# A transformer block on eight cores: one program block for attention and feed-forward, and another order of work at the second norm

**Trace summary.** One profiled execution on the slowest core, in us unless ns is written; L12 is line 12 of the kernel. 1 busy time (PEld: TensorE's weight loads), 2 busy tenths in 40 slices (PEclk: granted clock), 3 DMA queues, 4 the chain that ended last, 5 costly groups with the idle time before them and its releaser, 6 DMA issues. The chain is left out here.

```text
span 358.1 us, 5758 instructions; the slowest of 8 cores (355.0 to 358.1 us)
## 1 busy us (share of the span) xinstructions
PE 321.8 (90%) x1843; PEld 264.2 (74%) x1843; DVE 289.2 (81%) x758; ACT 219.2 (61%) x464; POOL 137.0 (38%) x88
## 2 busy tenths in 40 slices
PE   0369998997699899999999999999898899999995
PEld 0347887874498688788888888887686678888883
DVE  1699987667477999889978899878868588898984
ACT  1656055644994777876788678798766437654310
POOL 0009973485200278572573518465674000000000
PEclk9998999999999999999999999999989898899999
DMA  6999077533002932802054223423213049643001
GB/s 155 330 352 327 10 234 209 198 120 117 0 2 76 272 119 73 256 14 77 4 198 126 117 68 134 153 92 130 78 57 117 2 135 297 221 167 121 3 1 59
DMA packets 9966, 46.71 MB, mean 130 GB/s; under 512 B 976, under 2 KB 2512, under 8 KB 5968
## 3 DMA queue, kind: packets, MB, share of 16 engines
q1 hardware_dynamic: 8784, 42.15, 35.6%
q10 hardware_dynamic: 1152, 4.19, 3.7%
HBM read 45.82 MB, written 0.52 MB: 129 GB/s over the span
## 5 line engine op out<-in xcount | busy, mean ns | idle before, releaser
L141 POOL TENSOR_TENSOR w_lo<-w_raw,w_hi 128x1024 fp32r<-128x1024 f32 (+1 forms) x34 | 77.7, 2309 | 38.6 <-ACT w_hi L129 38.6
L852 ACT ACTIVATE prob<-prob,negmax 128x256 f32<-128x256 f32 (+1 forms) x60 | 33.4, 562 | 14.6 <-DVE negmax L1523 14.6
L129 ACT ACTIVATE w_hi<-w_raw 128x1024 fp32r<-128x1024 f32 (+1 forms) x38 | 36.8, 1015 | 0.0
L939 PE MATMUL side<-w_hi,hT_hi 128*128 128x512 f32 (+2 forms) x128 | 35.2, 398 | 1.0 <-DVE k_lo L1398 0.9
L1523 DVE CUSTOM_DVE_ANT_0 prob<-ps_s,mask_sb 128x256 f32<-128x256 f32 (+1 forms) x60 | 27.1, 487 | 10.8 <-PE ps_s L1128 10.4
L571 POOL TENSOR_TENSOR k_tok<-rope_parts 128x512 f32<-128x512 f32 (+1 forms) x12 | 15.2, 1263 | 49.6 <-DVE rope_parts L1294 49.6
L939 PE MATMUL side<-w_lo,hT_hi 128*128 128x512 f32 (+2 forms) x128 | 32.4, 374 | 0.0
L939 PE MATMUL side<-w_hi,hT_lo 128*128 128x512 f32 (+2 forms) x128 | 32.3, 374 | 0.0
L811 ACT ACTIVATE pt_hi<-ps_p 128x512 fp32r<-128x512 f32 (+2 forms) x44 | 21.4, 523 | 16.1 <-PE ps_p L1148 16.1
L939 PEld LDWEIGHTS side<-w_lo,hT_hi 128*128 128x128 f32 x128 | 23.5, 189 | 4.0
L939 PEld LDWEIGHTS side<-w_hi,hT_lo 128*128 128x128 f32 x128 | 23.4, 188 | 4.0
(11 more groups left out here) (299 smaller groups left out, 875.7 us busy)
## 6 DMA issues: line engine op xcount, KB each, us to landing
w_raw<-wo SPq DMA_DIRECT2D x4, 1024.0 KB, 4.7
w_raw<-wq SPq DMA_DIRECT2D x3, 1024.0 KB, 5.8
w_raw<-wk SPq DMA_DIRECT2D x3, 1024.0 KB, 14.3
x_raw<-x_turned SPq DMA_DIRECT2D x3, 1024.0 KB, 12.8
xg<-x_groups SPq DMA_DIRECT2D x3, 1024.0 KB, 7.1
w_raw<-wv SPq DMA_DIRECT2D x3, 1024.0 KB, 5.6
w_late_raw<-wd SPq DMA_DIRECT2D x3, 1024.0 KB, 6.6
w_mod<-wmod_first SPq DMA_DIRECT2D x4, 512.0 KB, 10.7
```

Of the source, the lines that this page charges most:

```text
L129: self.nc.scalar.activation(self.parts(u)[0][:, part, 0:n], raw[:, part, 0:n], ACT.Copy).then_inc(self.hi_done, 1)
L141: self.nc.gpsimd.tensor_tensor(self.parts(u)[1][:, part, 0:n], self.raw_place(u)[0][:, part, 0:n], f32(self.parts(u)[0][:, part, 0:n]), AL ...
L852: nc.scalar.activation(row, row, ACT.Exp, bias=negmax[:, c:c + 1], scale=-1.0, accum_out=den[:, c:c + 1]).then_inc(exped, 1)
L939: last = nc.tensor.matmul(out, left[a][:, c, left_cols], right[b][:, c, right_cols], start=(n == 0), stop=(not more and n == 3 * n_chunks ...
```

**Starting point.**

| what | value |
|---|---|
| median of 3 runs | 360.83 us |
| the profiled execution: its time | 359.87 us |
| its span on the slowest core, core 6 | 358.1 us |
| spans of the eight cores | 355.0 to 358.1 us |
| TensorE busy | 321.8 us (90%) |
| VectorE busy | 289.2 us (81%) |
| ScalarE busy | 219.2 us (61%) |
| GpSimd busy | 137.0 us (38%) |
| mean granted TensorE clock, core 6 | 0.976 of full speed |

**Computes.**

```python
mod = (_silu(L0_c) @ L0_wmod).reshape(L0_c.shape[0], 6, 1, -1)
sa, ca, ga, sb, cb, gb = (mod[:, 0], mod[:, 1], mod[:, 2], mod[:, 3], mod[:, 4], mod[:, 5])
h = _layernorm(x, axis=-1) * (1 + ca) + sa
x = x + ga * _L0_attn_ref(h, L0_attn_Wq, L0_attn_Wk, L0_attn_Wv, L0_attn_Wo, L0_attn_bo)
h = _layernorm(x, axis=-1) * (1 + cb) + sb
x = x + gb * _L0_ffn_ref(h, L0_ffn_w_gate, L0_ffn_w_up, L0_ffn_w_down)
```

**Patch.** It opens one block around both stages (at the bottom of the diff), so the meeting of all engines between them goes; semaphores take its place where tiles are handed over. Tile 0's turned row block stays in its bank: `ps_p[0]` is kept as `first_turned` and becomes `ps_t[0]`. ScalarE makes the high parts from PSUM by eight small operations per tile: four scale and shift a piece of 128 columns into the fp32r high part, and four scale and shift the same piece in place in PSUM; VectorE subtracts in one operation of 512 columns from there. VectorE's four scalings per tile and ScalarE's plain roundings go. TensorE waits for the high parts only before a product of chunk 0, and for the low parts ahead of its third pass; it turns tile 1 after 8 matmuls of the up product, not 4. ScalarE's list is reordered: the halves of u1 come on either side of the square root, and the residual copies after the eight operations. VectorE subtracts tile 0's high part between the first two operations of tile 1's residual, and splits g1 ahead of tile 1's low part, not after it. The diff, without what changes only its indentation:

```diff
-        banks = {i: (hold if i == last_bank else keep).enter_context(nc.psum_tensor(f"side{i}", [P, 512], F32))
-                 for i in (last_bank, *(i for i in range(SIDE_BANKS) if i != last_bank))}
-        last_sums = banks[last_bank]
+        last_sums = hold.enter_context(nc.psum_tensor(f"side{last_bank}", [P, 512], F32))
+        first_turned = hold.enter_context(nc.psum_tensor("ps_p0", [P, 512], F32))
+        banks = {i: last_sums if i == last_bank else keep.enter_context(nc.psum_tensor(f"side{i}", [P, 512], F32)) for i in range(SIDE_BANKS)}
...
-        ps_p = [keep.enter_context(nc.psum_tensor(f"ps_p{i}", [P, 512], F32)) for i in range(2)]
+        ps_p = [first_turned, keep.enter_context(nc.psum_tensor("ps_p1", [P, 512], F32))]
...
-        n_full = turn[:, 0, 0, :].rearrange("p (c n) -> p c n", c=HC)
+        first_high, first_full = [hold.enter_context(nc.semaphore(s)) for s in ("first_high", "first_full")]
...
-        with nc.Block() as block:
...
                 last_high(1)
+            act.wait_ge(n_turned, 1)
+            for c in range(HC):
+                scale, shift = [modc[:, j * HC + c:j * HC + c + 1] for j in (4, 3)]
+                nc.scalar.activation(ffn_hi[:, c, 0:P], ps_p[0][:, c * P:(c + 1) * P], ACT.Identity, bias=shift, scale=scale).then_inc(first_high, 1)
+            for c in range(HC):
+                scale, shift = [modc[:, j * HC + c:j * HC + c + 1] for j in (4, 3)]
+                nc.scalar.activation(ps_p[0][:, c * P:(c + 1) * P], ps_p[0][:, c * P:(c + 1) * P], ACT.Identity, bias=shift, scale=scale).then_inc(first_full, 1)
                 act.wait_ge(n_step, 3)
                 nc.scalar.activation(x1[:, 0, :], ps_p[1][:, :], ACT.Copy)
-                for part in (slice(0, 2), slice(2, 4)):
-                    act.wait_ge(n_step, 3 + part.stop // 2)
-                    nc.scalar.activation(ffn_hi[:, part, 0:P], n_full[:, part, :], ACT.Copy).then_inc(n_std, 1)
...
                 last_low(1)
-                dve.wait_ge(n_turned, 1)
-                dve.wait_ge(rope_done, len(ROPED))
-                for c in range(HC):
-                    scale, shift = [modc[:, j * HC + c:j * HC + c + 1] for j in (4, 3)]
-                    done = nc.vector.tensor_scalar(n_full[:, c, :], ps_p[0][:, c * P:(c + 1) * P], scale, shift, ALU.mult, ALU.add)
-                    if c % 2 == 1:
-                        done.then_inc(n_step, 1)
-                for part in (slice(0, 2), slice(2, 4)):
-                    dve.wait_ge(n_std, 1 + part.stop // 2)
-                    nc.vector.tensor_tensor(ffn_lo[:, part, 0:P], n_full[:, part, :], f32(ffn_hi[:, part, 0:P]), ALU.subtract).then_inc(n_step, 1)
...
-        ps_d = [last_sums, bank("ps_d1")]
         ps_g = [bank(f"ps_g{t}") for t in range(OWN)]
         ps_u = [bank(f"ps_u{t}") for t in range(OWN)]
-        ps_t = [bank(f"ps_t{t}") for t in range(OWN)]
+        ps_d = [last_sums, bank("ps_d1")]
+        ps_t = [first_turned, bank("ps_t1")]
...
-        n_full = h[:, 1, 0:HC // OWN, :].rearrange("p a (b n) -> p (a b) n", n=P)
...
-        with nc.Block() as block:
             @block.sync
             def _(sp):
+            sp.wait_ge(last_sum_done, 1)
                 w.load(sp, "d0")
                 for u in LOADED_LATE:
                     w.load(sp, u)
...
-                def split(step):
+            def split(step, halves=(0, 1)):
 
                     for u in LATE.get(step, []):
                         if step < 0:
-                            w.high(act, u)
+                        w.high(act, u, None, halves)
                         else:
                             kind, n = STEPS[step]
                             w.high(act, u, ({"g": g_done, "u": u_done, "d": down_done}[kind], OWN * (n + 1)))
 
+            split(-1, (0,))
                 act.wait_ge(n_step, 2)
                 nc.scalar.activation(std[:, :], mv[:, 1:2], ACT.Sqrt, bias=eps[:, 0:1]).then_inc(n_std, 1)
+            split(-1, (1,))
+            act.wait_ge(n_turned, 1)
+            for c in range(HC):
+                scale, shift = [modc[:, j * HC + c:j * HC + c + 1] for j in (4, 3)]
+                nc.scalar.activation(hT_hi[:, c, second], ps_t[1][:, c * P:(c + 1) * P], ACT.Identity, bias=shift, scale=scale).then_inc(n_high, 1)
+            for c in range(HC):
+                scale, shift = [modc[:, j * HC + c:j * HC + c + 1] for j in (4, 3)]
+                nc.scalar.activation(ps_t[1][:, c * P:(c + 1) * P], ps_t[1][:, c * P:(c + 1) * P], ACT.Identity, bias=shift, scale=scale).then_inc(n_full, 1)
                 act.wait_ge(n_step, 3)
                 nc.scalar.activation(x1[:, 1, :], ps_d[0][:, :], ACT.Copy).then_inc(x_copied, 1)
-                split(-1)
                 for step, (kind, n) in enumerate(STEPS):
                     if kind == "g":
...
-                        if n == 0:
-                            act.wait_ge(n_scaled, 1)
-                            nc.scalar.activation(hT_hi[:, :, second], n_full, ACT.Copy).then_inc(n_high, 1)
                         silus(n, 0)
...
-                TURN_SECOND_AT = 4
+            TURN_SECOND_AT = 8
 
...
                     name = f"{kind}{n}"
                     w.wait_split(pe, name)
                     hi, lo = w.parts(name)
                     for t in tiles:
-                        if n == 0 and t == 1:
-                            pe.wait_ge(n_low, 1)
+                    if n == 0:
+                        pe.wait_ge((first_high, n_high)[t], HC)
...
                         for a, b in ((hT_hi, hi), (hT_hi, lo), (hT_lo, hi)):
+                        if n == 0 and a is hT_lo:
+                            pe.wait_ge(n_low, t + 1)
                             for c in range(HC):
                                 if between and k == TURN_SECOND_AT:
                                     between()
...
                 dve.wait_ge(last_sum_done, 1)
                 nc.vector.tensor_tensor(ps_d[0][:, :], ps_d[0][:, :], gates[:, 0, :], ALU.mult).then_inc(z_done, 1)
+            dve.wait_ge(first_full, HC)
+            nc.vector.tensor_tensor(hT_lo[:, :, 0:P], ps_t[0][:, :].rearrange("p (c n) -> p c n", c=HC), f32(hT_hi[:, :, 0:P]), ALU.subtract).then_inc(n_low, 1)
                 dve.wait_ge(z_done, 1)
+            dve.wait_ge(z_step, 2 * OWN)
                 nc.vector.tensor_tensor(ps_d[0][:, :], ps_d[0][:, :], x1[:, 1, :], ALU.add).then_inc(x_done, 1)
                 dve.wait_ge(x_done, 1)
...
                 nc.vector.tensor_scalar(y[:, 1, :], ps_d[0][:, :], mv[:, 0:1], rstd[:, 0:1], ALU.subtract, ALU.mult).then_inc(n_step, 1)
-                dve.wait_ge(n_turned, 1)
-                for c in range(HC):
-                    scale, shift = [modc[:, j * HC + c:j * HC + c + 1] for j in (4, 3)]
-                    done = nc.vector.tensor_scalar(n_full[:, c, :], ps_t[1][:, c * P:(c + 1) * P], scale, shift, ALU.mult, ALU.add)
-                done.then_inc(n_scaled, 1)
-                dve.wait_ge(n_high, 1)
-                nc.vector.tensor_tensor(hT_lo[:, :, second], n_full, f32(hT_hi[:, :, second]), ALU.subtract).then_inc(n_low, 1)
                 w.low_on_vector(dve, "g1")
+            dve.wait_ge(n_full, HC)
+            nc.vector.tensor_tensor(hT_lo[:, :, second], ps_t[1][:, :].rearrange("p (c n) -> p c n", c=HC), f32(hT_hi[:, :, second]), ALU.subtract).then_inc(n_low, 1)
                 members(0, 0)
                 select(0)
                 split(-1)
...
-        x1, yacc, gates, ffn_hi, ffn_lo, eps, last_sums, last_sum_done = stage_attention(nc, ctx, wmod, wmod_first, x_groups, x_turned, c_rep, rope_first, rope_rest, masks, bo_rep, w, modc, ident, own)
-        stage_ffn(nc, w, x1, yacc, gates, modc, ffn_hi, ffn_lo, eps, last_sums, last_sum_done, ident, out)
+        with nc.Block() as block:
+            x1, yacc, gates, ffn_hi, ffn_lo, eps, last_sums, last_sum_done, first_turned, first_high, first_full, z_step = stage_attention(nc, block, ctx, wmod, wmod_first, x_groups, x_turned, c_rep, rope_first, rope_rest, masks, bo_rep, w, modc, ident, own)
+            stage_ffn(nc, block, w, x1, yacc, gates, modc, ffn_hi, ffn_lo, eps, last_sums, last_sum_done, first_turned, first_high, first_full, z_step, ident, out)
```

More of the change, by code:

```diff
@@ L738, in _ @@
-                for i in range(GT - NORMED_BESIDE):
-                    nc.scalar.activation(xg_tile(0, i), xg_tile(0, i), ACT.Identity, bias=offset[:, i:i + 1], scale=rstd[:, i:i + 1]).then_inc(xn_done, 1)
-                turned_high(0)
-                turned_high(1)
-                w.high(act, "G")
-                turned_high(2)
-                turned_high(3)
-                w.high(act, "Q0")
-                joint_high()
-                side(("H", 0))
-                side(("H", 1))
@@ new lines, in g_sums @@
+            def g_sums():
+                dve.wait_ge(g_copied, 1)
+                for hd in range(2):
+                    rows, others = slice(hd * D, hd * D + D), slice(D - hd * D, 2 * D - hd * D)
```

(29 more changed lines are left out.)

2367 lines of the change are left out of this document (1173 added, 1194 removed).

**After the run.** About level: a run takes 0.45% less time than it did.

The changed kernel takes 359.73 us (median of 7 runs), the kernel before 361.14 us beside it (7 runs). The ratio is 0.9955, with a 95% interval of 0.9937 to 0.9973: 1.6 us less, between 1.0 and 2.3. Where the two intervals overlap the gain is 1.0 to 1.4 us.

What follows compares the result with a forecast made beforehand. It took VectorE's first `members` as the point that sets the end. On core 6 this moved from T + 12.25 to T + 11.32, and the same 0.93 us off 360.83 gave 359.9 us, range 358.3 to 361.3.

Steps and rivals of the forecast that it cites:

- T: Moment the last attention matmul ends on a core, from which steps are counted; 277.03 us on core 6 before.
- the add: VectorE's residual add of tile 1, forecast about 2.2 us after T, behind a subtraction and a wait for ScalarE.
- the turn: TensorE's turn of tile 1 after its norm, forecast at T + 5.25, 1.42 us sooner than core 6 before.
- `members`: VectorE's first such operation, taken to set the end; forecast at T + 11.32, 0.93 us sooner than core 6.
- The operation I had to bound: ScalarE's 128-column scale and shift with SBUF operands, not in the trace; forecast 458 ns, 0.36 us apart.
- The meeting's time is paid back: In VectorE's tile 1 norm, the 1.40 us saved was forecast to go to 0.70 subtraction and 0.73 waiting.
- the likeliest case: The forecast itself, chance 0.53: `members` 0.93 us sooner, slowest core near 357.2, median 359.9 us.
- a clock that falls behind T: Sign of a wrong prediction; a granted clock of 1.00 was forecast in the 3 us behind T on all cores.
- The slower rival: Clock falls all the same during tile 0's gate and up product; 362.5 us, deciding from 1.65 us delay; chance 0.10.
- no row shows VectorE waiting for a load, so I count nothing: Loads of d0 and later, issued 4 to 5 us sooner on the sync engine, were given no gain.
- Only where the clock fell: Rival: where a core without a fall sets the time, nothing won, 0.19 us lost, 361.0 us; chance 0.27.
- TensorE's 2.5 us reach the end: Rival: VectorE's chain has unseen slack, so TensorE's earlier end of the first chunk counts; 358.3 us; chance 0.10.

Runs made afterwards that it cites:

- before_again: The kernel before, unaltered, profiled a second time in a single execution; 361.19 us.
- changed_again: The changed kernel, unaltered, timed once more beside the kernel before; 359.56 us, ratio 0.9974.
- changed_third: The changed kernel, unaltered, profiled a third time in a single execution; 359.45 us.
- u1_late: Changed kernel with ScalarE's second half of u1 moved from ahead of tile 1's turn to behind the residual copy; 360.65 us, ratio 0.999 to the kernel before.
- pe_extra: Changed kernel with four matmuls repeated on TensorE in tile 1's first up product; 359.87 us, ratio 0.9967 to the kernel before.
- turn4: Changed kernel with tile 1's turn back after 4 matmuls of the up product, not 8; 359.18 us, ratio 0.9967 to the kernel before.
- silu_early: Changed kernel with tile 0's silu and table load ahead of tile 1's eight ScalarE operations, u1's second half later; 357.56 us, ratio 0.992 to the kernel before.
- d0_late: Changed kernel with d0's load, and those listed behind it, not issued before the first silu is done; 360.75 us, ratio 1.0004 to the kernel before.
- old_norm: Changed kernel's single block, but norm scalings on VectorE and turn after 4 matmuls as before; 359.90 us, ratio 0.998 to the kernel before.
- old_norm_silu: The edits of old_norm and of silu_early together on the changed kernel; 360.88 us, ratio 0.9995 to the kernel before.

**Why the prediction was right, and where it was not.**

- **The steps.** The first gate matmul at T + 0.13 (forecast 0.1), the add at T + 2.00 (2.21), the turn at T + 5.17 (5.25), `members` at T + 11.17 (11.32). Ahead of the first down product there are two waits, 0.84 and 0.92, where one of 1.2 was forecast: the 0.35 us of the earlier trace rows come from an execution with a lower clock there, and in before_again TensorE waits at that place already, 0.5 us on four cores and 0.9 to 1.4 us on the others. The operation I had to bound takes 462 ns (458) at 0.35 us distance (0.36). By the Trainium skill's page "ScalarE: Activation LUTs" (What ACT_TABLE_LOAD costs) I had estimated 479 ns and 386 ns; the rows show 4% less and 9% less.
- **The meeting's time is paid back.** The add comes 0.17 us sooner although TensorE starts 1.3 us sooner. The most visible bracket of the timeline is nearly worthless on the chain; what it is worth goes through the clock. Where the clock does not fall, `members` is even 0.02 to 0.05 us later than before (11.17 against 11.12 to 11.15).
- **The clock.** Turns delayed by a fall: 12 of 24 cores in three profiles of before, 0 of 8 in the changed kernel's own. So the likeliest case came in. But a clock that falls behind T was one of the signs named for a wrong prediction, and in changed_again it fell on two cores: that none fell in the first profile was in part luck. That the turn "rests on the upper clock level" was right; that TensorE is idle for less does not make it certain: in the eight profiles of the changed kernel and of those variants that keep its order there (changed_again, changed_third, u1_late, pe_extra, turn4, silu_early, d0_late), 7 of 64 cores were delayed. The slower rival has its mechanism, at about a tenth per core, but it cost 0.3 to 1.3 us each time, and not the 1.65 us from which it decides.
- **The step that failed: "no row shows VectorE waiting for a load, so I count nothing".** I had looked at core 6. The same wait stood on cores 0, 2 and 4 of that execution, 0.3 to 0.6 us, named for ScalarE's high part and not for the load. Taking the loads' earlier place away left no measurable gain (d0_late). The term is 0.3 to 0.8 us on the core of each pair that loads second.
- **A term I had not weighed.** The longer wait ahead of the first down product costs not only its 0.9 us but on some cores the clock, about 0.9 us more from `members` to the end: on 4, 0 and 1 of 8 cores in the changed kernel's three profiles, 3 in turn4, 2 in u1_late, none in pe_extra. With 0 in changed_again as well, pe_extra proves nothing about it.
- **The size.** Forecast -0.93 us, measured -1.6 and -0.9. That the second is so near is in part luck, as the sum leaves out d0's load and the fall at the first down product, which go opposite ways. It was made against one core of one execution. The clock's part (1.12 us there) is a matter of chance between 0 and 2.4 us on each core, d0's comes on top, and the first down product's fall takes some of it back. How much of the mean belongs to each I can't say: it hangs on which core has the latest T, and that alone moves by some 0.7 us from one execution to the next (277.03 to 277.74 in five of them).
- **The rivals.** "Only where the clock fell" is half true: a core without a fall and with its loads in time gains nothing, but in each of the three profiles of before the slowest core has one of the two or both. "TensorE's 2.5 us reach the end" did not happen.

**What to carry to other kernels.**

Follow a removed wait through every engine to the operation that sets the end before you book it, and sum over several cores and executions, since a clock fall or a late load shows on half of them only. Where a change moves an engine's first step, look at which loads are issued behind it: their place may be worth as much as the chain (0.7 us on two of the three slowest cores here). And when the chain is known, put what it waits for (here the table load and silu) into a gap that the changed order has opened; that was worth more than the change itself.

**What the runs showed of the hardware.**

How often TensorE's clock fell went with the idle stretch, though the kernels compared differ in more than that, and it differed from core to core of one execution. The last attention matmuls have an idle stretch of 0.73 us in front in all kernels. With 0.13 us of idleness behind them a fall showed on 7 of 64 cores, with 0.79 us on 6 of 16 (old_norm, old_norm_silu), with 1.43 us on 12 of 24, with 2.32 us on 8 of 8. Equal waits of 0.91 us later on ended with a fall on anything from 0 to 4 of 8 cores. One load of 1 MB took 4.6 to 4.9 us from its issue to its landing on the core of a pair that issued it first, and 6.2 to 6.9 us on the other, in all 12 pairs of the three profiles of before. And one execution of the kernel before ran with a granted clock of 0.82 to 0.88 on all cores for 16 us, two others did not.
